# A vision-transformer layer with experts on one core: router ranks placed in the next group's steps, a row-major down projection, and residual additions on GpSimd

## The chip, the cores and the metric

One core of one Trainium2 chip runs the whole kernel in one launch. The metric is the device time of that core in microseconds (us). The engines are TensorE (PE in the profile; PEld is its weight load), VectorE (DVE), ScalarE (ACT), GpSimd (POOL) and SyncE (SP), which issues most DMAs. Each engine works through its own instructions in program order and waits on semaphores.

## The reference, cut to what matters

Images of 128 x 3 x 224 x 224 become 64 patch tokens each and one class token, of 128 numbers. An attention layer and a feed-forward layer with 16 experts (two per token), a shared expert and a last dense block follow, both with residuals:

```python
tokens = einsum('bpi,hi->bph', patches, W) + b        # i = 3*28*28
h = concat([cls, tokens], 1) * pos_embed
x = layernorm(h)                                      # attention over a window of 64 preceding steps
h = h + sigmoid(concat([softmax(x @ x_window) @ x_window, x]) @ W_c)
x = layernorm(h)
g = layer_norm(x) ; gate = softmax((g @ router_w + router_b) / 0.7) ; vals, idx = top_k(gate, 2)
mix = sum_k vals_k * (silu(g @ ew1[idx_k] + eb1[idx_k]) @ ew2[idx_k] + eb2[idx_k])
shared = 0.25 * (silu(g @ sw1 + sb1) @ sw2 + sb2)
moe = mix + shared
ff = silu(layer_norm(moe) @ ff_w1 + ff_b1) @ ff_w2 + ff_b2
return h + (x + moe + ff)
```

## The kernel before

The 8,192 patch tokens are 64 tiles of 128; four tiles make a group (`GT`), so there are 16 groups, and a seventeenth of one tile with all class tokens, which is run first as part of body 0. Three stages follow each other.

**Stage 1, lines 1020 and 1468 and 699** (`body` on VectorE, TensorE and ScalarE, each written out by hand in the order in which that engine is to work; numbered g). The attention part of body g works on group g, its router part (h2, `z`, `gates`, `ranks`, places) on the tokens whose attention body g-1 finished. While group g goes through attention and the router, TensorE computes the patch embedding of group g+1 in between. That embedding is 12 *patch units* of a group, two halves of six: a unit of four columns of the patch is eight f32 matmuls of 256 columns, the last of each half (units 5 and 11) is short, two matmuls. Before a unit runs, ScalarE has to copy its pixels into order (`copy_units`, line 612, called as `high(lo, hi)` for the group ahead and `high_next` for the one after; TensorE's `patch`, line 1383, waits for `xact_ready` of each unit). The tile `xf` has one buffer per unit of a half. VectorE moves the blocks that ScalarE copies from (line 912).

TensorE's steps in a body, each a helper that waits for what it needs: t1 (transposes of the embedding `hF`), `t_th` (transposes of the attention output of the group before), t2 (transposes of the normalised `xh`), `scores`, t3 (transposes of the attention weights `a_bd`), `context`, `t_zz` (transposes of `z`, the router's input), `gates`, the two `w` matmuls (line 1510 and 1513), and between them `ranks`: small bf16 matmuls that count how many earlier tokens chose each expert. `patches(lo, hi)` stands between them. Before, the order is: t1, unit 0, `t_th`, 1 and 2, t2, 3, `scores`, 4 to 7, t3, 8, `context`, `t_zz`, 9, `gates`, 10 and 11, `w`, `ranks`, `w`.

ScalarE's order: unit 4, `take_x` (two copies behind t2), units 5 and 6, `take_s` (the exp of the scores), 7 and 8, `take_a` (behind t3), 9, `take_c`, `take_z` (hT, for `gates`), 10 and 11, `take_r`, `route_b` (the exp of the gates), `take_patch` (hF, for the next t1), unit 0 of the group after, `take_w`, units 1 to 3.

VectorE ends a body with the tail that turns gates into places: sums the exp, adds `base` to the ranks in PSUM, multiplies with the one-hot `oh`, and writes `posg`, which GpSimd's `scatter` (line 853) uses to write the rows of `z` into the experts' lists in DRAM. GpSimd's order is: power for the first norm, power for the second (`rstd`, line 845), eight indirect DMAs for the group before.

**Stage 2** runs 80 tiles of 256 rows through their expert, four per round: SP loads weights and rows, TensorE does `up` (line 1564) and `down` (line 1575), GpSimd scatters the results to `y_tok`. At the end of each round SP also loads the residual of a group back (`r_res`).

**Stage 3** (step3, q) works on 17 groups again. VectorE mixes the two experts' rows and the shared expert's into `moe` (`mix0`, `mix1`, line 1270), takes statistics, `norm` (which also adds `moe` to `r_res`, line 1303), `z_out` (line 985) once GpSimd has done the power, `h4_low` (line 1307), `out3`. TensorE does `ff_up` (line 1603), `t_out3`, `t_z`, `ff_down` (line 1619): the down projection comes out feature-major in bank 4, ScalarE adds its bias (`ff_out`, line 810), and TensorE transposes it into bank 7, where `out3` adds it to the residual. SP stores.

```python
def ff_down(q, nt=GT):
    for c in range(EC):
        pe.wait_ge(u_used, q * EC + c + 1)
        ins = pe.matmul(bank[4][:, 0:nt * P], fw2_t[:, c], ffs[:, c, 0:nt * P], start=c == 0, stop=c == EC - 1)
    ins.then_inc(ffd_done, 1)
```

Of the kernel before, what the change touches and what calls it, by code (L numbers as in the profile page):

```python
# [108 lines left out]
def build(nc, consts, x, tok_w, tok_b, cls_tok, pos, w_c, ln_g, ln_b, r_w, r_b, ew1, eb1, ew2, eb2,  # L109
          sw1, sb1, sw2, sb2, f_g, f_b, fw1, fb1, fw2, fb2, out):  # L110
    with ExitStack() as ctx:
# [25 lines left out]
        sbq = sb("sbq", [P, D])  # L137
        pos_t = sb("pos_t", [P, D])
# [53 lines left out]
        oF = carve(GTOK)  # L192
# [90 lines left out]
        def tiles_of(b, w=D):  # L283
# [33 lines left out]
        dve_step = sem("dve_step")  # L317
# [92 lines left out]
        def _(sp):  # L410
# [112 lines left out]
            for dst, src in ((fw1_t, fw1), (fw2_t, fw2.rearrange("(c p) d -> p c d", p=P))):  # L523
# [3 lines left out]
            with sp.Fori(1, 1 + GROUPS) as i:  # L527
                for n in range(4):
                    expert_loads(i * 4 + n, 4 + n)
                sp.dma_start(r_res[:, bass.ds(i * GTOK - GTOK, GTOK)].rearrange("p (t d) -> p t d", t=GT),  # L530
                             r_dram[:, bass.ds(i * GT - GT, GT)]).then_inc(r_loaded, 16)
# [48 lines left out]
        def _(act):  # L580
# [118 lines left out]
            def body(g, k, h, ahead=2, nt=GT, fill=False):  # L699
# [23 lines left out]
                high(9, 10)  # L723
# [4 lines left out]
                high(10, 12)  # L728
# [79 lines left out]
            def ff_out(q, nt=GT):  # L808
                act.wait_ge(ffd_done, q + 1)
                act.activation(oF[:, 0:nt * P], bank[4][:, 0:nt * P], ACT.Identity, bias=col(V_FB2)).then_inc(oF_ready, 1)  # L810

# [23 lines left out]
        def _(pool):  # L835
# [65 lines left out]
            with pool.Fori(2, GROUPS + 1) as q:  # L901
                norms3(q)


        @block.vector
        def _(dve):
# [112 lines left out]

            def body(r, k, h_, nt=GT, attn=True, ahead=2, fill=False):  # L1020
# [3 lines left out]
                slot = r * nk - nk if nt == GT else PATCH_TILES * TOPK  # L1024
# [113 lines left out]
                dve.wait_ge(gexp_ready, r + 1)  # L1138
                gsm_step = link(dve.tensor_reduce(gsm[:, 0:nt], d18[:, 0:nt, 0:E], AX.X, ALU.add))

                dve.wait_ge(p_done, r + 1)
                base4 = bc(base[:, :].unsqueeze(1), [P, nt, E])
                for s in range(TOPK):
                    ins = dve.tensor_tensor(pp[:, 0:nt, s], p_ps[:, 0:nt], base4, ALU.add)
                pp_step = link(ins)
                settle(gsm_step)
                gsm_step = link(dve.reciprocal(rgsm[:, 0:nt], gsm[:, 0:nt]))
                settle(pp_step)
                link(dve.tensor_tensor(base[:, :], base[:, :], p_ps[:, nt], ALU.add))
                pk = pp[:, 0:nt].rearrange("p t k e -> p (t k) e")  # L1150
                pp_step = link(dve.tensor_tensor(pk, pk, oh[:, 0:nk], ALU.mult))
                settle(gsm_step)
                w_out = w_all[:, bass.ds(slot, nk)].rearrange("p (t k) -> p t k", k=TOPK)
# [220 lines left out]
        def _(pe):  # L1374
# [93 lines left out]
            def body(g, k, h, ahead=True, nt=GT, fill=False):  # L1468
# [11 lines left out]
                if fill:  # L1480
                    sh_up(1)
# [198 lines left out]
```

## Time and profile before

| | |
|---|---|
| median of 3 runs | 981.07 us (980.94 to 986.26) |
| profiled execution | 981.78 us |
| its span, first to last instruction | 979.9 us |
| mean granted TensorE clock | 0.964 of 2.4 GHz |
| TensorE busy | 883.3 us (90% of the span) |
| VectorE, ScalarE, GpSimd busy | 686.3, 578.4, 430.1 us |
| stage 1, to about | 445 us |
| handover with the class group, expert lists, first loads, to about | 515 us |
| stage 2, to about | 800 us |
| stage 3, to the last store | 980 us |

Rows of a profile are read so: an instruction's line in the kernel, engine, operation, output and inputs by the program's names (`region` is the large buffer that most tiles are cut from), count, busy time, and in brackets how long the engine had stood idle before it and whose instruction ended that. Neighbouring instructions of one kind are merged into one row with a count. Matmuls are pipelined: a row's length runs to the end of its last result, so the distance from one row's start to the next is what an instruction costs TensorE.

### The profile page before, as it was taken

The numbers are of one execution on the slowest core, as the hardware profiler recorded it, in microseconds if no ns is written. First come the engines' busy times: TensorE is split into PE (matmuls) and PEld (weight loads), VectorE is DVE, ScalarE is ACT, GpSimd is POOL, SyncE is SP. The second block draws the span as 40 slices with busy tenths as digits, with TensorE's granted clock in tenths as the row PEclk, the third lists the DMA queues.
The fourth block names the chain that finished last, engine by engine and source line by source line (L and its number), as shares of the span: only waits on it lengthen the run. The fifth ranks groups of instructions, "written<-read, shape, count | busy, mean of one in ns | idle before, by whom it ended". The sixth has DMA issues, their size and how long they took to land.

```text
span 979.9 us, 21483 instructions
## 1 busy us (share of the span) xinstructions
PE 883.3 (90%) x5474; PEld 753.4 (77%) x5474; DVE 686.3 (70%) x2305; ACT 578.4 (59%) x1016; POOL 430.1 (44%) x357
## 2 busy tenths in 40 slices
PE   1799999999999999998809999999999968988885
PEld 1677878887888888887609999999999967655553
DVE  8458778787888788877626777677667645677882
ACT  2556667676676666667605655556656544555553
POOL 6012355555555555553533666666666630111110
PEclk9799999999999999999858999999999998999998
DMA  9999999999888889422277888888888732133321
GB/s 225 227 229 215 224 242 252 256 249 236 226 225 223 227 225 228 125 75 89 74 217 244 245 254 250 247 249 246 252 246 248 225 127 68 43 93 93 94 77 39
DMA packets 193770, 186.89 MB, mean 191 GB/s; under 512 B 16397, under 2 KB 168170, under 8 KB 193482
## 3 DMA queue, kind: packets, MB, share of 16 engines
q1 hardware_dynamic: 182064, 165.64, 63.9%
q0 software_dynamic: 9376, 19.42, 5.9%
q10 hardware_dynamic: 2298, 1.46, 0.6%
q8 instruction: 12, 0.20, 0.1%
q14 instruction: 20, 0.16, 0.1%
HBM read 150.42 MB, written 36.04 MB: 190 GB/s over the span
## 4 chain that ended last, share of the span: by engine, by line
PE 55%; issue 19%; DVE 12%; DMA 4%; POOL 4%; SPq 3%; ACT 0%; DVEq 0%; POOLq 0%; ACTq 0%
PE bank L1391 19%; PE bank L1575 13%; PE bank L1564 11%; POOL rstd L845 3%; PE bank L1396 3%; SPq L421 2%; DMA region<-in_x 2%; PE bank L1553 2%; PE bank L1413 1%; PE bank L1427 1%; DVE xh L985 1%; PE bank L1405 1%; DVE region L912 1%; DVE st L976 1%; POOL region L390 1%
## 5 line engine op out<-in xcount | busy, mean ns | idle before, releaser
L1391 PE MATMUL bank<-xf,wp 128*128 128x256 f32 x1280 | 311.8, 390 | 1.5 <-ACT xf L623 1.4
L1391 PEld LDWEIGHTS bank<-xf,wp 128*128 128x128 f32 x1280 | 234.0, 189 | 42.1 <-ACT xf L623 1.7
L845 POOL TENSOR_TENSOR rstd<-var,neghalf 128x4 f32<-128x4 f32 (+2 forms) x51 | 95.1, 1865 | 360.8 <-DVE var L994 149.4
L886 POOL DMA_INDIRECT y_tok<-region,dsti x160 | 169.3, 1058 | 127.2 <-DVE region L1218 91.2
L774 ACT ACTIVATE region<-bank,cols 128x256 f32<-128x256 f32 x320 | 135.1, 478 | 114.8 <-PE bank L1564 112.1
L623 ACT ACTIVATE xf<-region 128x1024 f32<-128x1024 f32 x160 | 174.3, 1134 | 2.7 <-PE bank L1391 2.7
L861 POOL DMA_INDIRECT z_rows<-z,posg x130 | 148.8, 1144 | 37.7 <-issue 37.7
L1575 PE MATMUL bank<-region 128*128 128x128 f32 x1280 | 155.8, 275 | 0.0
L1575 PEld LDWEIGHTS bank<-region 128*128 128x128 f32 x1280 | 149.9, 192 | 0.0
L1564 PE MATMUL bank<-parts 128*128 128x256 f32 x960 | 136.0, 292 | 1.0 <-DVE parts L1227 0.9
L1564 PEld LDWEIGHTS bank<-parts 128*128 128x128 f32 x960 | 121.3, 193 | 2.3 <-issue 1.8
L912 DVE COPY region<-region 32x1792 f32<-32x1792 f32 x96 | 104.5, 1089 | 18.5 <-DMA region<-in_x 15.9
L1232 DVE CAST parts<-region 128x256 fp32r<-128x256 f32 x80 | 23.5, 294 | 58.4 <-ACT region L764 38.3
L1619 PE MATMUL bank<-region 128*128 128x512 f32 (+1 forms) x136 | 58.6, 574 | 0.0
L1227 DVE TENSOR_TENSOR parts<-region,parts 128x512 fp32r<-128x512 f32 x80 | 55.7, 696 | 2.7
L1603 PE MATMUL bank<-parts,wparts 128*128 128x512 f32 (+1 forms) x204 | 54.7, 417 | 0.5 <-DVE region L1016 0.5
L764 ACT ACTIVATE region<-bank,cols 128x256 f32<-128x256 f32 x80 | 45.2, 565 | 7.7 <-PE bank L1553 7.7
L1603 PEld LDWEIGHTS bank<-parts,wparts 128*128 128x128 f32 x204 | 37.5, 188 | 15.1 <-issue 7.7
L1553 PE MATMUL bank<-cst,region 128*128 128x128 f32 x160 | 31.4, 279 | 19.3 <-DMA region<-z_rows 19.3
L795 ACT ACTIVATE region<-bank,cols 128x512 f32<-128x512 f32 (+1 forms) x68 | 45.1, 670 | 3.5 <-PE bank L1603 3.4
L1396 PE MATMUL bank<-cst,region 128*128 128x128 f32 x130 | 21.0, 284 | 24.8 <-DVE region L985 24.4
L1225 DVE CAST parts<-region 128x512 fp32r<-128x512 f32 x80 | 34.3, 429 | 11.5 <-DMA region<-in_L_ffn_ew 10.7
(181 smaller groups left out, 1240.1 us busy)
## 6 DMA issues: line engine op xcount, KB each, us to landing
region<-in_x SPq DMA_DIRECT2D x384, 196.0 KB
region<-in_L_ffn_ew SPq DMA_DIRECT2D x160, 256.0 KB
region<-z_rows SPq DMA_DIRECT2D x80, 130.0 KB
region<-y_tok SPq DMA_DIRECT2D x16, 512.0 KB, 5.9
out<-region SPq DMA_DIRECT2D x65, 64.0 KB
ht_dram<-hT SPq DMA_DIRECT2D x16, 256.0 KB, 4.6
r_dram<-rr SPq DMA_DIRECT2D x16, 256.0 KB, 3.2
region<-ht_dram SPq DMA_DIRECT2D x16, 256.0 KB, 3.0
```

Source lines behind the costliest of these rows:

```text
L623: ins = act.activation(xquad[i].rearrange("p q t j -> p t q j"), src[:, :, 4 * i:4 * i + 4].rearrange("p t (q j) -> p t q j", j=2), ACT.Copy)
L774: act.activation(ehT[n % 2][:, c], bank[1 + c][:, 0:EROWS], ACT.Silu, bias=bias[c])\
L845: pool.tensor_tensor(dst, var, neghalf[:, 0:var.shape[1]], ALU.pow).then_inc(ready, 1)
L861: pool.indirect_dma_start(z_rows, bass.IndirectOffsetOnAxis(posg[k][:, n:n + 1], 0), z[k][:, t], None).then_inc(z_free[k], 16)
L886: pool.indirect_dma_start(y_tok, bass.IndirectOffsetOnAxis(dsti[n % 2][:, i:i + 1], 0), yout[n % 2][:, i], None).then_inc(y_free[n % 2], 16)
L912: dve.tensor_copy(dst, src).then_inc(block_moved, 1)
L1227: dve.tensor_tensor(w1l[n % 2], w1b[n % 4], w1h[n % 2], ALU.subtract).then_inc(w1l_ready, 1)
L1391: ins = pe.matmul(out_cols, wp[:, s], cols_in, start=s == 0, stop=s == MAIN - 1)
L1564: ins = pe.matmul(bank[1 + c][:, 0:EROWS], w[n % 2][:, c * P:(c + 1) * P], v[n % 2], start=i == 0, stop=i == len(terms) - 1)
L1575: ins = pe.matmul(bank[5 + n % 2][:, i * P:(i + 1) * P], ehT[n % 2][:, c, i * P:(i + 1) * P], w2b[n % 4][:, c], start=c == 0, stop=c == EC ...
L1603: ins = pe.matmul(dst, w[:, c * P:(c + 1) * P], v[:, 0:nt * P], start=i == 0, stop=i == len(terms) - 1)
L1619: ins = pe.matmul(bank[4][:, 0:nt * P], fw2_t[:, c], ffs[:, c, 0:nt * P], start=c == 0, stop=c == EC - 1)
```

## The change

1. **Ranks and places.** TensorE's `ranks(g)` moves from between the `w` matmuls of body g to body g+1, behind unit 0 and ahead of `t_th`. VectorE's tail becomes a function `place`, with a semaphore `place_step` of its own, called in the next body between the `xh` normalisation and h2. Body 0 keeps both at its end.
2. **Patch units.** Behind it, one more patch unit stands ahead of t2, and every later one is taken one place earlier; ScalarE copies unit 10 ahead of `take_c`.
3. **Row-major down projection.** `ff_down` makes `ffs` the stationary operand and `fw2` the moving one, 16 f32 matmuls of 128 columns into bank 4 or 7 by turns. `ff_out`, `t_out3` and the tile `oF` go. The bias `fb2` is loaded to all partitions (`fbq`) and added to the residual by VectorE in stage 2 (`fb2_rows`, once a round); SP loads the residual at the start of a round instead of its end.
4. **Residual additions.** The addition of `moe` to `r_res` goes from VectorE's `norm` to GpSimd, behind the power of the same group; `mix0`, which overwrites `moe`, waits for it.

```diff
 # ScalarE, body
                 take_a(g)
-                high(9, 10)
+                high(9, 11)
 ...
                 take_c(g)
                 take_z(g, k, h, nt)
-                high(10, 12)
+                high(11, 12)
 # GpSimd
-            def norms3(q):
+            def norms3(q, nt=GT):
                 rstd(var4_ready, q + 1, rstd1[:, :], var1[:, :], rstd4_ready)
+                res = r_res[:, bass.ds(q * GTOK, nt * D)].rearrange("p (t d) -> p t d", t=nt)
+                pool.tensor_tensor(res, res, moe[:, 0:nt], ALU.add).then_inc(res_ready, 1)
 # VectorE, body: the tail of 14 operations, from wait_ge(gexp_ready) to posg, becomes place(r, k, nt)
                     normalise(xh, h[k], mv, rstd1, GT).then_inc(xh_ready, 1)
+                if not (isinstance(r, int) and r <= 1):
+                    place(r - 1, 1 - k)
                 dve.wait_ge(t4_done, r + 1)
 # VectorE, stage 2
+            def fb2_rows(g, nt=GT):
+                dve.wait_ge(r_loaded, g * 16 + 16)
+                res = r_res[:, bass.ds(g * GTOK, nt * D)].rearrange("p (t d) -> p t d", t=nt)
+                dve.tensor_tensor(res, res, bc(fbq[:, :].unsqueeze(1), [P, nt, D]), ALU.add)
 # VectorE, stage 3
                     dve.wait_ge(z4_ready, q)
+                    dve.wait_ge(res_ready, q)
 ...
                 dve.tensor_scalar(var1[:, 0:nt], mv[:, 0:nt, 1], EPS, None, ALU.add).then_inc(var4_ready, 1)
-                res = r_res[:, bass.ds(q * GTOK, nt * D)].rearrange("p (t d) -> p t d", t=nt)
-                dve.tensor_tensor(res, res, moe[:, 0:nt], ALU.add).then_inc(dve_step3, 1)
 ...
-            def out3(q, nt=GT):
-                dve.wait_ge(tout3_done, q + 1)
+            def out3(q, k, nt=GT):
+                dve.wait_ge(res_ready, q + 1)
+                dve.wait_ge(ffd_done, q + 1)
                 res = r_res[:, bass.ds(q * GTOK, nt * D)].rearrange("p (t d) -> p t d", t=nt)
-                dve.tensor_tensor(res, tiles_of(7)[:, 0:nt], res, ALU.add).then_inc(out_ready, 1)
+                dve.tensor_tensor(res, tiles_of(FFD_BANK[k])[:, 0:nt], res, ALU.add).then_inc(out_ready, 1)
 # TensorE, body
                 patches(0, 1)
+                if not (isinstance(g, int) and g <= 1):
+                    ranks(g - 1)
                 t_th(g, nt)
-                patches(1, 3)
+                patches(1, 4)
 ...
-                patches(3, 4)
+                patches(4, 5)
                 scores(g)
-                patches(4, 8)
+                patches(5, 9)
 ...
-                patches(8, 9)
+                patches(9, 10)
                 context(g)
                 t_zz(g, k, nt)
-                patches(9, 10)
+                patches(10, 11)
                 gates(g, k, nt)
-                patches(10, 12)
+                patches(11, 12)
                 pe.matmul(w_ps[:, :], wc[:, 1], xT[:, :], start=True, stop=False)
-                ranks(g, nt)
+                if isinstance(g, int) and g == 0:
+                    ranks(0, nt)
 # TensorE, stage 3
+                    for t in range(nt):
+                        ins = pe.matmul(bank[FFD_BANK[k]][:, t * P:(t + 1) * P], ffs[:, c, t * P:(t + 1) * P], fw2_t[:, c],
+                                        start=c == 0 and t == 0, stop=c == EC - 1 and t == nt - 1)
```

## Rows read from the trace of the kernel before

**Rows 1.** Busy time by stretch: PE, PEld, DVE, ACT, POOL, clock, DMA, GB/s

```profile
108.64:396.95 288.31, 285.24 (x1519) 234.04 (x1518) 232.76 (x848) 196.23 (x276) 153.70 (x111) 1.00 0.90 235
...
520.00:796.00 276.00, 274.32 (x2383) 273.11 (x2382) 188.84 (x552) 162.84 (x415) 168.32 (x159) 1.00 0.82 236
...
838.78:954.62 115.84, 102.60 (x394) 64.53 (x393) 91.68 (x336) 69.17 (x100) 20.04 (x15) 1.00 0.29 84
```

**Rows 2.** In order of time, TensorE in one group of stage 1 (start, us)

```profile
243.19 0.66 PE L1396 MATMUL bank<-cst,xh 128*128 128x128 f32 x4 [0.43 <-DVE xh L985]
...
245.49 1.05 PE L1405 MATMUL bank<-xs,fm 128*128 128x128 f32 x8
246.38 1.97 PE L1391 MATMUL bank<-xf,wp 128*128 128x256 f32 x8
248.18 0.59 PE L1391 MATMUL bank<-xlast,wp 128*128 128x256 f32 x2
...
252.66 1.97 PE L1391 MATMUL bank<-xf,wp 128*128 128x256 f32 x8
...
257.60 0.96 PE L1427 MATMUL bank<-rw,hT 128*128 128x16 f32 x8
...
262.68 0.60 PE L1396 MATMUL bank<-cst,fm 128*128 128x128 f32 x4
...
265.36 3.77 PE L1391 MATMUL bank<-xf,wp 128*128 128x256 f32 x16
```

**Rows 3.** In order of time, ScalarE in the same group

```profile
248.72 2.17 ACT L623 ACTIVATE xf<-region 128x1024 f32<-128x1024 f32 x2
252.85 0.60 ACT L664 ACTIVATE fm<-bank 128x512 f32<-128x512 f32 x1 [1.97 <-PE bank L1396]
253.35 1.13 ACT L623 ACTIVATE xf<-region 128x1024 f32<-128x1024 f32 x1
...
260.45 0.26 ACT L660 ACTIVATE d<-d 128x72 f32<-128x72 f32 x1 [0.52 <-DVE d L1126]
260.92 0.69 ACT L631 ACTIVATE fm<-bank,cols 128x512 f32<-128x512 f32 x1 [0.20 <-PE bank L1391]
261.50 1.13 ACT L623 ACTIVATE xf<-region 128x1024 f32<-128x1024 f32 x1
```

**Rows 4.** In order of time, TensorE between stage 1 and stage 2

```profile
447.73 2.00 PE L1453 MATMUL bank<-parts,wparts 128*128 128x512 f32 x6 [2.02 <-DVE parts L1008]
...
472.39 0.20 PE L1433 MATMUL bank<-m,pref 128*128 128x64 bf16 x1 [1.61 <-DVE m L1133]
```

**Rows 5.** In order of time, the loop of stage 3 in one group

```profile
863.44 0.69 DVE L1303 TENSOR_TENSOR region<-region 128x512 f32 x1
863.55 1.45 POOL L845 TENSOR_TENSOR rstd<-var,neghalf 128x4 f32<-128x4 f32 x1 [6.84 <-DVE var L1301]
...
865.04 1.12 DVE L985 TENSOR_SCALAR region<-region,mv,rstd 128x128 f32<-128x128 f32 x4 [0.90 <-POOL rstd L845]
...
866.21 0.66 PE L1396 MATMUL bank<-cst,region 128*128 128x128 f32 x4 [1.02 <-DVE region L985]
...
868.38 0.69 DVE L1307 TENSOR_TENSOR parts<-region,parts 128x512 fp32r<-128x512 f32 x1 [0.58 <-ACT parts L801]
```

**Rows 6.** In order of time, VectorE and GpSimd side by side or alone

```profile
10.32 1.34 DVE L925 COPY zeros<-cst 128x4 f32<-128x4 f32 x1
...
19.05 1.58 POOL L390 MEMSET region<- 32x1792 f32 x1 [5.56 <-PE bank L1380]
...
81.50 1.01 POOL L845 TENSOR_TENSOR rstd<-var,neghalf 128x4 f32<-128x4 f32 x1 [17.98 <-DVE var L994]
...
480.55 1.27 DVE L985 TENSOR_SCALAR z<-h,mv,rstd 128x128 f32<-128x128 f32 x4 [1.79 <-POOL rstd L845]
```

**Rows 7.** Busy time by stretch, as in rows 1, behind the wait at 447.73

```profile
448.00:452.00 4.00, 4.00 (x14) 3.23 (x13) 1.53 (x6) 2.73 (x5) 0.00 (x0) 0.60 0.75 261
```

**Rows 8.** In order of time, VectorE's last operation

```profile
971.51 0.29 DVE L1319 TENSOR_TENSOR region<-bank,region 128x128 f32<-128x128 f32 x1 [0.99 <-PE bank L1396]
```

More of the change, by code:

```diff
@@ L137, in build @@
         sbq = sb("sbq", [P, D])
+        fbq = sb("fbq", [P, D])
         pos_t = sb("pos_t", [P, D])
@@ L1018, in sh_rows, with place, link, settle @@
                    .then_inc(shr_ready, 1)
+            def place(r, k, nt=GT):
+                m = [0]
+                nk = nt * TOPK
+                slot = r * nk - nk if nt == GT else PATCH_TILES * TOPK
+                def link(ins):
+                    m[0] += 1
+                    ins.then_inc(place_step, 1)
+                    return m[0]
+                def settle(n):
+                    dve.wait_ge(place_step, r * P_STEPS + n)
+                dve.wait_ge(gexp_ready, r + 1)
+                gsm_step = link(dve.tensor_reduce(gsm[:, 0:nt], d18[:, 0:nt, 0:E], AX.X, ALU.add))
+                dve.wait_ge(p_done, r + 1)
+                base4 = bc(base[:, :].unsqueeze(1), [P, nt, E])
+                for s in range(TOPK):
+                    ins = dve.tensor_tensor(pp[:, 0:nt, s], p_ps[:, 0:nt], base4, ALU.add)
+                pp_step = link(ins)
+                settle(gsm_step)
+                gsm_step = link(dve.reciprocal(rgsm[:, 0:nt], gsm[:, 0:nt]))
+                settle(pp_step)
+                link(dve.tensor_tensor(base[:, :], base[:, :], p_ps[:, nt], ALU.add))
+                pk = pp[:, 0:nt].rearrange("p t k e -> p (t k) e")
+                pp_step = link(dve.tensor_tensor(pk, pk, oh[:, 0:nk], ALU.mult))
+                settle(gsm_step)
+                w_out = w_all[:, bass.ds(slot, nk)].rearrange("p (t k) -> p t k", k=TOPK)
+                dve.tensor_tensor(w_out, d18[:, 0:nt, E:E + TOPK], bc(rgsm[:, 0:nt].unsqueeze(2), [P, nt, TOPK]), ALU.mult)
+                settle(pp_step)
+                settle(link(dve.tensor_reduce(posf[:, 0:nk], pk, AX.X, ALU.add)))
+                dve.tensor_copy(posg[k][:, 0:nk], posf[:, 0:nk]).then_inc(pos_ready, 1)
+                assert m[0] == P_STEPS, m[0]
             def body(r, k, h_, nt=GT, attn=True, ahead=2, fill=False):
@@ L1137, in body @@
                     sh_rows(5)
[L1138 to L1153, printed above, removed]
-                dve.tensor_tensor(w_out, d18[:, 0:nt, E:E + TOPK], bc(rgsm[:, 0:nt].unsqueeze(2), [P, nt, TOPK]), ALU.mult)
-                settle(pp_step)
-                settle(link(dve.tensor_reduce(posf[:, 0:nk], pk, AX.X, ALU.add)))
-                dve.tensor_copy(posg[k][:, 0:nk], posf[:, 0:nk]).then_inc(pos_ready, 1)
                 assert m[0] == A_STEPS * attn + R_STEPS, m[0]
+                if isinstance(r, int) and r == 0:
+                    place(0, k, nt)
             for g, u in ((0, 1), (1, 0)):
@@ L1163, in _ @@
             body(0, 0, 0, nt=1)
-            groups(dve, 1, GROUPS - 3, body)
-            one(body, GROUPS - 3)
+            one(body, 1)
+            groups(dve, 2, GROUPS - 2, body)
             body(GROUPS - 2, 0, GROUPS // 2 - 1, ahead=1)
@@ L1327, in step3 @@
                 if out:
-                    out3(q - 1, out)
+                    out3(q - 1, 1 - k, out)
                 if m2:
@@ L1369, in _ @@
             step3(GROUPS, 0, GROUPS // 2, m1=0, m2=0)
-            out3(GROUPS, 1)
+            out3(GROUPS, 0, 1)
         @block.tensor
@@ L1526, in _ @@
             body(0, 0, 0, nt=1)
-            groups(pe, 1, GROUPS - 1, body)
+            one(body, 1)
+            groups(pe, 2, GROUPS - 2, body)
+            one(body, GROUPS - 2)
             body(GROUPS - 1, 1, GROUPS // 2 - 1, ahead=False, fill=True)
+            ranks(GROUPS - 1)
             t_th(GROUPS)
@@ L1639, in _, with step3 @@
             pe.wait_ge(shr_ready, GROUPS + 1)
-            def step3(q, k, h, out=True, z1=GT, now=GT):
+            def step3(q, k, h, z1=GT, now=GT):
                 ff_up(q, now)
-                if out:
-                    t_out3(q - 1)
                 if z1:
                     t_z(q + 1, z1)
-                ff_down(q, now)
-            step3(0, 0, 0, out=False)
+                ff_down(q, k, now)
+            step3(0, 0, 0)
             groups(pe, 1, GROUPS - 1, step3)
```

53 lines of the change are left out of this document (26 added, 27 removed).

## Prediction, made before the changed kernel was run

> **What bounds the kernel now.** I read the busy time of each engine by stretch first, then one period of each stage in order of time, then the waits. In stage 1 (patch embedding, attention, router) eleven groups take 288.31 us, 26.21 each, and TensorE is busy for 285.24 of them at full granted clock [rows 1]. In stage 2 (experts) TensorE is busy for 274 of 276 us; VectorE has 87 us to spare [rows 1]. In stage 3 fourteen groups take 115.84 us, 8.27 each, and TensorE is busy for only 102.60 [rows 1]: something else sets that period.
>
> *Stage 1.* TensorE's order holds: from one xh transpose (243.19) to the 16 matmuls at 265.36 are 22.17 us, those 16 take 3.60 (8 take 1.80: 246.38 to 248.18), so the work of a group is 25.77 and its waits average 0.44 [rows 2]. A patch unit can only run once ScalarE has copied it, and ScalarE works in program order: the copy of units 7 and 8 stands behind the exp of the scores (starts 248.72), that of unit 9 behind `take_a` (starts 253.35) [rows 3].
>
> *Stage 3.* The period is a loop: VectorE's variance, GpSimd's power, VectorE's `z_out`, TensorE's `t_z`, ScalarE's two copies, `h4_low`, then the mix and its statistics. GpSimd's power starts 0.11 after the residual addition and takes 1.45; `z_out` follows 0.04 behind it; TensorE had waited 1.02 for it; `h4_low` had waited 0.58 for ScalarE [rows 5].
>
> **Part by part.**
>
> *Patch units one place earlier.* The moved `ranks` cost the same in either place, some 0.16 us. What matters is that TensorE now takes units 1 to 3 before the xh transposes, 4 before the scores, 5 to 8 before the a transposes, 9 before the context, 10 before the gates; ScalarE's order moves only unit 10 (ahead of `take_c`). The 0.44 of waiting on xh goes, since 1.80 of matmul now covers it. In exchange, by TensorE's pace [rows 2] against the moments at which ScalarE finishes [rows 3]:
> - Unit 7. Its copy ends at 248.72 + 1.13 = 249.85, 4.36 behind the start of the scores (245.49). TensorE needs it after scores 0.89, the short unit 5 (0.43) and unit 6 (1.80), at 3.12. It waits 1.24 and some 0.04 of hand-over: 1.28. Before, a full unit more stood there, unit 4. VectorE cannot close this: score mask, maximum and exp are latency behind the scores themselves.
> - Unit 9. Its copy is issued behind `take_a`, which waits for the a transposes. It ends at 253.35 + 1.13 = 254.48; TensorE is ready at 252.66 [rows 2, 3]. Wait with hand-over: 1.89. Before, unit 8 stood there, copied ahead of `take_a`.
> - t1. ScalarE does the gate's exp (2.85 behind the start of the gates, 260.45 to 257.60) ahead of `take_patch`: 0.26 and 0.69, so the next group's t1 can start 3.83 behind the gates. TensorE arrives earlier: today's 5.08 (257.60 to 262.68) less unit 10 and the ranks, 3.12. Wait 0.71.
> - Unit 0 of the group after. Its copy starts 0.11 before `take_patch` ends (261.50 to 261.61) and takes 1.13; TensorE arrives 0.49 after. Wait 0.61.
>
> Sum 4.49, less 0.44: **+4.05 a group**, period 30.3. The order of both engines is fixed, so none of the four can be hidden by starting earlier; later events (xh, `z`, hT) had slack of over a microsecond and get more. `place` (14 small VectorE operations, some 1.4 us) goes between xh and h2; what queues behind it is h2, var2, GpSimd's second power and the scatter of the group before, and the scores come 1.8 us later than before relative to t1, so it stays covered; uncovered it would cost its 1.4 a group. The scatter's positions come a quarter of a period later, but GpSimd already issued them behind the second power.
>
> Groups 1 to 13 pay it in full: 52.7. Group 0, with one tile, pays the waits of units 7, 9 and 0: about +3.3. In group 14 units 7 and 9 wait (+2.7), but `place` no longer stands ahead of the shared weights, for which TensorE waited 2.02; in group 15 `place` comes in front of h2 (+1.5 at worst) and the wait of 1.61 for m2 ahead of the last `w` matmul goes [rows 4]. Together I take +0.5 (from -3 to +4). **Stage 1: +56.5.**
>
> *Stage 2.* VectorE adds `fb2` to the residual 17 times at 0.69 (the size of its stage-3 addition) in 87 us of idle time [rows 1, 5]; SP's load of that residual only moves from the end of one four-tile round to the start of the next. Nothing; 12 if TensorE had no slack at all.
>
> *Stage 3, row-major `ff_down`.* Same number of columns: 32 matmuls of 128 for 8 of 512, at 0.225 for 256 [rows 2] 3.6 us both ways. `t_out3` and ScalarE's `ff_out` go, but neither is in the loop: TensorE waits 1.02 in each period already [rows 5]. It saves at the end only: the last `out3` waited 0.99 behind the output's bias and transpose [rows 8], and two `t_out3` of 0.44 go: -1.9.
>
> *Stage 3, GpSimd's residual addition.* Two effects on the loop. First a gain: the power of four columns takes 1.01 when VectorE is idle [rows 6] and 1.45 beside VectorE's residual addition [rows 5], that is 0.87 behind its end: -0.42. Second, the new GpSimd addition starts as `z_out` does. The rows show the two engines shutting each other out: a VectorE copy of four columns took 1.34 us, until a GpSimd memset had ended, and four `z` operations beside a GpSimd instruction took 1.27 where they take 1.12 [rows 5, 6]. No row has the addition. Below it is one stream of 512 at the memset's rate (1.58 for 1,792): 0.45. Above, three such streams and the whole 1.01 of a power as start: 2.4. I take three streams, 1.3, nearest to VectorE's own two-input form. It would start some 0.2 behind the power (as the instruction beside `z` did), get in after the first `z_out` operation, and hold the other three until 1.5; they need 0.86: `z_out` ends at 2.36 instead of 1.16. +1.2 - 0.42 = **+0.78 a group**, 15 groups: +11.7 (0.45: +0.3 each; 2.4: +1.9 each). `mix0` waits for the addition but stands later still.
>
> The Trainium skill, "SBUF — State Buffer", section "SBUF: two separate sides", says that GpSimd and those VectorE instructions that use the shared pair lock it for a whole instruction, whoever starts first; the trace agrees in the 1.34. "GPSIMD Engine Reference", section "3.1 Elementwise — side-by-side cycle accounting", has 4,497 ns for an addition of 2,048 elements; an estimate from that page is 1.12 for 512, which would make the step +0.6 a group and the total 1046. No run here shows it yet.
>
> **Sum.** 56.5 + 0 + 11.7 - 1.9 = +66.3, on the profiled execution's 981.8 (its span of 979.9 and 1.9 around): 1048. The median of the runs shown, 981.07, is 0.7 lower, so 1047.4; I say 1048.
>
> **Rivals.**
> - *No collision in stage 3.* `z_out` keeps its place and GpSimd adds behind it: only the -0.42 is left, -6.3. Against: the 1.27 and the 1.34 [rows 6]. Time 1048 - 18 = 1030. Chance 0.15.
> - *The clock falls in stage 1.* After the wait of 2.02 [rows 4] the granted clock was at its lower level (1.2 GHz) for most of 448 to 452, mean 0.60 [rows 7]; the new wait of 1.89 stands beside transposes, much like that one. In stage 3 waits of 1.02 left it at 1.00 [rows 1, 5]. A fall costs 4.00 x 0.40 = 1.6. One in each of 14 groups: +22, 1070; in a third of them, +7, which is inside my own range. Chance of ten falls or more: 0.13.
> - *Only the two waits forced by the scores and a, 7 and 9,* since ScalarE or VectorE catches up elsewhere: 14 x 1.32 less, 1029. Against: the gates' exp is as fixed as the others. Chance 0.05.
> - *Faster: the waits are free because TensorE isn't what paces stage 1.* The DMA share there is 0.90 [rows 1]; if the image loads set the 26.21, TensorE's waits only replace others. Then stage 1 gives 0 and at the handover -3, stage 3 without collision -6.3, the end -1.9: 971. It decides if the period without waits is under 26.2 less 4.5, that is if TensorE's busy rows overstate its work by 4 us. Against: its starts follow each other at the matmuls' own distance [rows 2]. Chance 0.04.
>
> **How the numbers follow.** Forecast 0.63. Its own range, by the addition's bounds, the handover and a few clock falls, is 1036 to 1066. The range goes down to the no-collision case and up to the falls: 1028 to 1070. Measurement tells about 1% from no change here. Faster by over 1%: 0.04; within 1%: 0.02; slower: 0.94.
>
> **What would show it.** In the changed profile: stage-1 periods of 30.3, with TensorE waiting about 1.3 and 1.9 for ScalarE's xf copies twice in each group, 0.7 for its hF and 0.6 for unit 0, and none for xh; in stage 3 the power at 1.01, the GpSimd addition at 1.3, `z_out` spread over 2.2, a period of 9.05. It is wrong if unit 9's copy is found ahead of `take_a`, or stage-1 periods stay near 26.2.

## The result, and the profile after

| | before | after |
|---|---|---|
| median | 982.01 us (978.92 to 986.26, 10 runs) | 1049.59 us (1048.08 to 1050.62, 10 runs) |
| ratio | | 1.0683, 95% interval 1.0664 to 1.0702 |
| span of the profiled execution | 979.9 us | 1049.1 us |
| mean granted TensorE clock | 0.964 | 0.971 |

The changed kernel is slower by 67.6 us; 1048 was forecast. (The median of before is over more runs here than in the table ahead of the prediction.) Line numbers from here on are those of the changed kernel. The busy time by stretch of the changed kernel, twelve groups of stage 1 and fourteen of stage 3; columns as in [rows 1]:

```profile
115.23:480.21 364.98, 320.30 (x1659) 255.17 (x1658) 252.46 (x925) 211.05 (x302) 173.02 (x120) 1.00 0.71 191
901.54:1024.75 123.21, 98.65 (x677) 86.73 (x676) 95.80 (x321) 59.32 (x85) 31.53 (x28) 1.00 0.27 79
```

A group of stage 1 takes 364.98 / 12 = 30.41 (26.21 in [rows 1]), and TensorE, busy for nearly all of a group before, now stands idle for 45 of 365 us at full clock. The DMA share fell from 0.90 to 0.71, so it is not the loads that set this pace. A group of stage 3 takes 8.80 (8.27). TensorE in one group of stage 1, in order of time, beside [rows 2]:

```profile
276.49 1.97 PE L1423 MATMUL bank<-xf,wp 128*128 128x256 f32 x8
279.55 3.87 PE L1423 MATMUL bank<-xf,wp 128*128 128x256 f32 x16 [1.09 <-ACT xf L625]
283.26 0.60 PE L1428 MATMUL bank<-cst,a_bd 128*128 128x128 f32 x4
285.58 2.07 PE L1423 MATMUL bank<-xf,wp 128*128 128x256 f32 x8 [1.72 <-ACT xf L625]
...
292.80 1.02 PE L1548 MATMUL bank<-fm,wc 128*128 128x512 f32 x2
294.35 0.66 PE L1428 MATMUL bank<-cst,fm 128*128 128x128 f32 x4 [0.53 <-ACT fm L633]
295.38 2.07 PE L1423 MATMUL bank<-xf,wp 128*128 128x256 f32 x8 [0.38 <-ACT xf L625]
...
303.33 0.60 PE L1428 MATMUL bank<-cst,xh 128*128 128x128 f32 x4
```

Four waits for ScalarE, in the places forecast, and none for `xh` any more. The costliest group on the profile's page says the same of the whole run (before, its idle time was 1.5):

```profile
L1423 PE MATMUL bank<-xf,wp 128*128 128x256 f32 x1280 | 312.9, 393 | 48.5 <-ACT xf L625 48.5
```

ScalarE in the same group, beside [rows 3]. The copy of units 7 and 8 begins behind the exp (L658); that of units 9 and 10 behind `take_a` (L666), ahead of which ScalarE stood idle 3.39 us, time enough for the copy that TensorE then waits for:

```profile
278.06 0.42 ACT L658 ACTIVATE s_t<-s_t 128x256 f32<-128x256 f32 x1 [1.81 <-DVE s_t L1115]
278.39 2.12 ACT L625 ACTIVATE xf<-region 128x1024 f32<-128x1024 f32 x2
283.90 0.60 ACT L666 ACTIVATE fm<-bank 128x512 f32<-128x512 f32 x1 [3.39 <-PE bank L1428]
284.39 2.13 ACT L625 ACTIVATE xf<-region 128x1024 f32<-128x1024 f32 x2
```

The loop of stage 3, beside [rows 5]:

```profile
936.75 1.01 POOL L842 TENSOR_TENSOR rstd<-var,neghalf 128x4 f32<-128x4 f32 x1 [6.55 <-DVE var L1335]
937.74 1.26 POOL L896 TENSOR_TENSOR region<-region 128x512 f32 x1
937.80 2.06 DVE L985 TENSOR_SCALAR region<-region,mv,rstd 128x128 f32<-128x128 f32 x4 [1.13 <-POOL rstd L842]
939.91 0.66 PE L1428 MATMUL bank<-cst,region 128*128 128x128 f32 x4 [1.83 <-DVE region L985]
```

The power is down from 1.45 to 1.01; `z_out` is spread over 2.06 instead of 1.12 and ends 0.86 behind the addition's end (939.00), about the length of three of its four operations (0.84).

**Where the 69.2 us of span went**, by matching events of both traces:

| stretch | before | after | difference |
|---|---|---|---|
| to the first group's power | 56.74 | 57.34 | +0.6 |
| first power to third (groups 0 and 1) | 51.90 | 57.89 | +6.0 |
| twelve groups of stage 1 | 314.28 | 364.98 | +50.7 |
| from there to the third `t_in` of stage 2, TensorE's transposes of a tile's rows (the handover) | 94.73 | 98.96 | +4.2 |
| stage 2, to stage 3's first power | 292.46 | 293.18 | +0.7 |
| to the loop of stage 3 | 28.67 | 29.19 | +0.5 |
| fourteen groups of stage 3 | 115.84 | 123.21 | +7.4 |
| the end | 25.3 | 24.4 | -0.9 |

### The profile page after: what moved, and what is told of

The parts are those of the page before. It is cut to its first block and busy times, and to the rows that moved or that the text cites. A ratio compares the mean times of both kernels' runs of the same rounds, so it can differ in the third digit from the quotient of the medians.

```text
span 1049.1 us, 22056 instructions
## 1 busy us (share of the span) xinstructions
PE 885.7 (84%) x5793; PEld 776.0 (74%) x5793; DVE 698.3 (67%) x2305; ACT 562.7 (54%) x999; POOL 447.1 (43%) x374
## 5 line engine op out<-in xcount | busy, mean ns | idle before, releaser
L842 POOL TENSOR_TENSOR rstd<-var,neghalf 128x4 f32<-128x4 f32 (+2 forms) x51 | 89.4, 1753 | 409.6 <-DVE var L994 187.9
L883 POOL DMA_INDIRECT y_tok<-region,dsti x160 | 166.3, 1039 | 131.4 <-DVE region L1239 97.6
L858 POOL DMA_INDIRECT z_rows<-z,posg x130 | 154.2, 1186 | 38.8 <-issue 38.8
L1613 PE MATMUL bank<-region 128*128 128x128 f32 x1280 | 155.8, 275 | 0.0
L1613 PEld LDWEIGHTS bank<-region 128*128 128x128 f32 x1280 | 149.9, 192 | 0.0
L1153 DVE TENSOR_TENSOR lg<-bank,rb 128x64 f32<-128x64 f32 (+1 forms) x17 | 3.8, 222 | 96.9 <-PE bank L1459 96.9
L1660 PE MATMUL bank<-region 128*128 128x128 f32 x520 | 60.9, 275 | 0.0
L1660 PEld LDWEIGHTS bank<-region 128*128 128x128 f32 x520 | 59.4, 192 | 0.1
L1641 PE MATMUL bank<-parts,wparts 128*128 128x512 f32 (+1 forms) x204 | 49.5, 391 | 0.5 <-DVE region L1016 0.5
L1591 PE MATMUL bank<-cst,region 128*128 128x128 f32 x160 | 31.4, 279 | 19.8 <-DMA region<-z_rows 19.8
L985 DVE TENSOR_SCALAR region<-region,mv,rstd 128x128 f32<-128x128 f32 x65 | 33.4, 573 | 19.2 <-POOL rstd L842 19.2
```

What stands on the lines that cost most here:

```text
L842: pool.tensor_tensor(dst, var, neghalf[:, 0:var.shape[1]], ALU.pow).then_inc(ready, 1)
L858: pool.indirect_dma_start(z_rows, bass.IndirectOffsetOnAxis(posg[k][:, n:n + 1], 0), z[k][:, t], None).then_inc(z_free[k], 16)
L883: pool.indirect_dma_start(y_tok, bass.IndirectOffsetOnAxis(dsti[n % 2][:, i:i + 1], 0), yout[n % 2][:, i], None).then_inc(y_free[n % 2], 16)
L1613: ins = pe.matmul(bank[5 + n % 2][:, i * P:(i + 1) * P], ehT[n % 2][:, c, i * P:(i + 1) * P], w2b[n % 4][:, c], start=c == 0, stop=c == EC ...
L1641: ins = pe.matmul(dst, w[:, c * P:(c + 1) * P], v[:, 0:nt * P], start=i == 0, stop=i == len(terms) - 1)
L1660: ins = pe.matmul(bank[FFD_BANK[k]][:, t * P:(t + 1) * P], ffs[:, c, t * P:(t + 1) * P], fw2_t[:, c], start=c == 0 and t == 0, stop=c == E ...
```

## Experiments

Four questions: do ScalarE's four waits make up stage 1's loss, is moving ranks and place free, what holds `z_out`, and does anything in stage 2 cost.

### ScalarE's order, one copy after the other

```diff
 # e2_u9, on the changed kernel
-                high(7, 9)
+                high(7, 10)
                 take_a(g)
-                high(9, 11)
+                high(10, 11)
 # e3_u9u7, further
-                high(5, 7)
+                high(5, 8)
                 take_s(g)
-                high(7, 10)
+                high(8, 10)
 # e4_order, further
-                route_b(g, nt)
                 if ahead:
                     take_patch(g + 1)
                 high_next(0, 1)
+                route_b(g, nt)
                 take_w(g + 1)
```

> The changed kernel with ScalarE's copy of unit 9 ahead of take_a. Theory: of the four waits only the one for unit 9 goes (1.9 a group): period 28.5, time about 1049.6 - 14 x 1.9 = 1023. The waits of 1.3 (unit 7), 0.7 (hF) and 0.6 (unit 0) stay as they are. Rival (ScalarE is late as a whole, so what is not waited here is waited at the next copy): period stays at 30.0 or above, time above 1044.

> As e2_u9, and the copy of unit 7 ahead of the exp of the scores. Theory: a further 1.3 a group, period 27.2, time about 1005. Rival: the exp now comes up to 1.1 later, a and its transposes are late, and TensorE waits for a_bd instead: period 28 or more, time above 1015.

> As e3_u9u7, and the next group's take_patch and its unit 0 ahead of the gates' exp. Theory: the waits of 0.7 at t1 and 0.6 at unit 0 go too, and with no wait for xh the period is TensorE's own work, 25.8, which is 0.4 below that of the kernel before: time about 1049.6 - 14 x 4.6 = 985. Rival: TensorE still waits for hF, because its copy takes 0.67 behind the last patch unit whatever stands ahead: period 26.3 to 26.5, time about 993.

| | time, us | ratio to before, 95% interval | stage-1 group |
|---|---|---|---|
| changed | 1049.59 | 1.0683 (1.0664 to 1.0702) | 30.41 |
| e2_u9 | 1020.0 | 1.0375 (1.0324 to 1.0426) | 28.44 |
| e3_u9u7 | 1002.2 | 1.0194 (1.0143 to 1.0244) | 27.07 |
| e4_order | 986.3 | 1.0027 (1.0005 to 1.0049) | 25.92 |

All three came out as their theories said (28.5, 27.2 and 25.8 a group). Each step takes away just its wait: 1.97, 1.37 and 1.15 a group. The idle rows of TensorE in e2_u9, and then in e3_u9u7, over one group:

```profile
236.98 3.87 PE L1423 MATMUL bank<-xf,wp 128*128 128x256 f32 x16 [1.09 <-ACT xf L625]
249.80 0.66 PE L1428 MATMUL bank<-cst,fm 128*128 128x128 f32 x4 [0.53 <-ACT fm L633]
250.83 2.07 PE L1423 MATMUL bank<-xf,wp 128*128 128x256 f32 x8 [0.38 <-ACT xf L625]
```

```profile
241.28 0.66 PE L1428 MATMUL bank<-cst,fm 128*128 128x128 f32 x4 [0.53 <-ACT fm L633]
242.32 2.07 PE L1423 MATMUL bank<-xf,wp 128*128 128x256 f32 x8 [0.38 <-ACT xf L625]
```

In e4_order no row of TensorE between 140 and 420 us shows idle time; by the starts of its rows, 0.19 is left ahead of the `a_bd` transposes (24 matmuls from 245.75 at 0.225 end at 251.16, the transposes start at 251.35). That leaves 25.73 of work, where 25.77 was worked out. The rival "ScalarE is late as a whole" is out: the same copies, put ahead of the steps in which it waits for others, are on time. The 63 us between the changed kernel and e4_order are the order of ScalarE's queue and nothing else. Not all of it is won in the twelve groups: the handover in the table above, 98.96 in the changed kernel, takes 96.16, 95.30 and 94.62 in e2_u9, e3_u9u7 and e4_order, and took 94.73 before.

### The old unit boundaries, with ranks and place moved

```diff
 # e1_bounds: TensorE's and ScalarE's unit numbers as before the change
-                patches(1, 4)
+                patches(1, 3)
 ...
-                patches(11, 12)
+                patches(10, 12)
```

> The changed kernel with the patch-unit boundaries of the kernel before in TensorE's and ScalarE's order (3, 4, 8, 9, 10, 12 instead of 4, 5, 9, 10, 11, 12); ranks and place stay in the next group's steps. Theory (the four waits for ScalarE's copies come from the boundaries, and nothing of stage 1's loss from ranks and place): stage-1 period from 30.4 back to 26.2, TensorE's waits for xf units under 0.1 each, and the time about 1049.6 - 14 x 4.2 = 991. Rival (moving ranks and place itself costs, since place stands ahead of h2): the period stays above 27.5, a wait on xh or scores shows, time above 1010.

Measured: 998.97 us, ratio 1.0147 (1.0098 to 1.0195), 26.70 a group. Neither number was right: the four waits go, but a new one of 0.43 stands in every group, for unit 7's copy. TensorE, then VectorE, where `place` runs from 249.93 to 251.26 and so puts h2 and the score mask behind it (L1112) 1.33 later:

```profile
252.61 1.05 PE L1437 MATMUL bank<-xs,fm 128*128 128x128 f32 x8
...
258.12 2.07 PE L1423 MATMUL bank<-xf,wp 128*128 128x256 f32 x8 [0.43 <-ACT xf L625]
```

```profile
249.93 0.21 DVE L1036 TENSOR_REDUCE gsm<-d 128x4 f32<-128x64 f32 x1
...
251.26 0.69 DVE L1097 SCALAR_TENSOR_TENSOR h<-bank,h 128x512 f32<-128x512 f32 x1
...
254.81 0.86 DVE L1112 TENSOR_TENSOR s_t<-bank,cst 64x256 f32<-64x256 f32 x2
```

The mask starts 2.20 behind the scores, where before it was 1.10 (246.59 by VectorE's trace, to 245.49 in [rows 2]). By the starts of TensorE's rows this costs 0.59 at unit 7 (255.73 + 1.80 to 258.12), 0.11 in the matmuls behind the wait, and 0.28 at the `a_bd` transposes (260.03 to 260.31): 0.98, and 25.73 + 0.98 = 26.71. The 0.44 for `xh` is gone here too, since VectorE no longer has the tail to do when t1 comes; so the net is 26.70 - 26.21 = 0.49 a group. (The 1.0147 holds more than that: e1_bounds also has the change's stage 3, which by itself is at 1.0083, see g1_stage3.) In the changed kernel `place` is covered: VectorE has stood idle 1.09 when the scores come.

```profile
276.26 0.86 DVE L1112 TENSOR_TENSOR s_t<-bank,cst 64x256 f32<-64x256 f32 x2 [1.09 <-PE bank L1437]
```

### The new boundaries, with ranks and place unmoved

```diff
 # g2_units, on the kernel before: patches and high as in e4_order; ranks stays between the two w matmuls
-                patches(10, 12)
+                patches(11, 12)
                 pe.matmul(w_ps[:, :], wc[:, 1], xT[:, :], start=True, stop=False)
                 ranks(g, nt)
```

> The kernel before with the shifted patch-unit boundaries and ScalarE's order of e4_order, but ranks and place where they were, ranks ahead of the w matmul. Theory (moving ranks is what lets the boundaries shift): m2 is ready 3.5 behind the start of the gates, and with one unit less between them TensorE comes to ranks at 2.1, so it waits some 1.35 for m2 in each group: period 25.75 + 1.35 = 27.1, time about 981 + 14 x 0.9 = 993. Rival (ranks' place is indifferent): period 25.8, no wait for m2, time 976.

Measured: 994.0 us, ratio 1.0126 (1.0086 to 1.0166), 27.10 a group, as the theory said. TensorE in g2_units:

```profile
265.61 1.02 PE L1510 MATMUL bank<-fm,wc 128*128 128x512 f32 x2
267.83 0.20 PE L1433 MATMUL bank<-m,pref 128*128 128x64 bf16 x1 [1.20 <-DVE m L1133]
```

From the first `w` matmul (0.86 of it) to the ranks 1.36 are lost in each group. Moving ranks is thus what lets the boundaries shift, and the shift is what covers `place`; each alone costs (27.10 and 26.70 a group against 26.21), and both together pay only with the third part that the change lacks, ScalarE's order (25.92).

### What holds z_out

```diff
 # e5_dve_norm, on the changed kernel: GpSimd's addition goes, VectorE adds ahead of z_out
                 dve.tensor_scalar(var1[:, 0:nt], mv[:, 0:nt, 1], EPS, None, ALU.add).then_inc(var4_ready, 1)
+                dve.tensor_tensor(res, res, moe[:, 0:nt], ALU.add).then_inc(res_ready, 1)
 # e6_dve_behind: the same line behind z_out
                 normalise(z4, moe, mv, rstd1, nt).then_inc(z4_ready, 1)
+                dve.tensor_tensor(res, res, moe[:, 0:nt], ALU.add).then_inc(res_ready, 1)
 # e7_one_tile: GpSimd's addition over one tile
-                pool.tensor_tensor(res, res, moe[:, 0:nt], ALU.add).then_inc(res_ready, 1)
+                pool.tensor_tensor(res, res, moe[:, 0], ALU.add).then_inc(res_ready, 1)
 # g4_pool_late: GpSimd's addition waits for z_out
+                pool.wait_ge(z4_ready, q + 1)
                 pool.tensor_tensor(res, res, moe[:, 0:nt], ALU.add).then_inc(res_ready, 1)
```

> The changed kernel with stage 3's residual addition back on VectorE, between var4 and z_out; row-major ff_down and stage 1 as changed. Theory (the whole loss of stage 3 is GpSimd's addition shutting z_out out): z_out back at 1.12, power back at 1.45, period 8.80 to 8.27, time 1049.6 - 15 x 0.53 = 1042. Rival (the row-major down projection on the two banks costs part of it): period 8.5 or more.

> The residual addition on VectorE too, but behind z_out. Theory: power 1.01 and z_out 1.12, both at their undisturbed length; the addition of 0.69 now stands ahead of h4_low, which had waited 0.58 for ScalarE, so 0.1 of it shows: period 8.27 - 0.44 + 0.1 = 7.9, time 1049.6 - 15 x 0.9 = 1036. Rival (VectorE's queue is full, what stands in it anywhere counts): period 8.27 or above, time 1042.

> The changed kernel in which GpSimd adds one tile of the four (the other three tiles' residual addition is left out of the output). Theory (z_out is held for as long as GpSimd's addition lasts): addition 0.45 instead of 1.26, z_out 1.2 to 1.5 instead of 2.06, period 8.1 to 8.3, time about 1041. Rival (z_out is slow for another reason, as the semaphore traffic or moe being read by both): z_out stays at 1.8 or more and the period at 8.6 to 8.8.

> The changed kernel with GpSimd's addition behind z_out: it waits for z4_ready. Theory (one engine holds the other out for the length of its instruction): z_out is back at 1.12; now out3 and mix0 on VectorE stand against the addition, and mix0 waits for it anyway: mix0 starts 1.3 to 2.0 behind z_out where in e6_dve_behind it starts 1.1 behind, period 8.0 to 8.7, time 1038 to 1048. Rival (only z_out's form of instruction is held out, VectorE's other work runs beside it freely): mix0 starts at 1.3, period 8.0.

| | time, us | ratio, 95% interval | group | power | GpSimd's addition | z_out |
|---|---|---|---|---|---|---|
| changed | 1049.59 | 1.0683 | 8.80 | 1.01 | 1.26 | 2.06 |
| e5_dve_norm | 1040.4 | 1.0625 (1.0597 to 1.0653) | 8.27 | 1.43 | none | 1.11 |
| e6_dve_behind | 1035.1 | 1.0550 (1.0520 to 1.0580) | 7.85 | 1.01 | none | 1.12 |
| e7_one_tile | 1036.2 | 1.0567 (1.0543 to 1.0591) | 7.98 | 1.01 | 0.45 | 1.25 |
| g4_pool_late | 1042.4 | 1.0615 (1.0580 to 1.0649) | 8.47 | 1.01 | 1.28, behind | 1.11 |

The loop of e7_one_tile, whose output lacks the residual of three tiles in four:

```profile
931.42 1.01 POOL L842 TENSOR_TENSOR rstd<-var,neghalf 128x4 f32<-128x4 f32 x1 [6.54 <-DVE var L1335]
932.41 0.45 POOL L896 TENSOR_TENSOR region<-region 128x128 f32 x1
932.48 1.25 DVE L985 TENSOR_SCALAR region<-region,mv,rstd 128x128 f32<-128x128 f32 x4 [1.13 <-POOL rstd L842]
```

With an addition 0.81 shorter (0.45 for 1.26) `z_out` is 0.81 shorter (1.25 for 2.06), and the group 0.82 (7.98 for 8.80): the addition is paid one for one, less what the first `z_out` operation covers. (Its group of 7.98 lies below the 8.1 to 8.3 expected, its `z_out` within the 1.2 to 1.5.) That is one engine held out for the whole instruction of the other: in both kernels `z_out` ends 0.86 or 0.87 behind the addition's end, the length of three of its four operations, as if none of the three had gone forward beside it, which a general slowing by traffic would not give. The Trainium skill's page "SBUF — State Buffer", section "SBUF: two separate sides", describes such a lock of the port pair that VectorE and GpSimd share; this pair of runs agrees.

e5_dve_norm shows the other half: with VectorE's addition beside it the power takes 1.43, without it 1.01. Its group is back at the 8.27 of the kernel before although its down projection is row-major, so that part of the change costs and gains nothing in the loop, and its rival is out. And e6_dve_behind collects both: the addition stands where neither the power nor `z_out` is beside it.

g4_pool_late has its group within the range that its theory gave, but the mechanism behind the first 0.4 is the rival's:

```profile
932.42 1.11 DVE L986 TENSOR_SCALAR region<-region,mv,rstd 128x128 f32<-128x128 f32 x4 [1.13 <-POOL rstd L842]
933.45 0.68 DVE L1352 TENSOR_TENSOR region<-bank,region 128x512 f32 x1
933.73 1.28 POOL L897 TENSOR_TENSOR region<-region 128x512 f32 x1 [1.35 <-DVE region L986]
935.38 1.14 DVE L1304 SCALAR_TENSOR_TENSOR region<-region,w_all 128x128 f32<-128x128 f32 x4 [1.25 <-POOL region L897]
```

`out3` (L1352, PSUM and one SBUF input) and the addition overlap by 0.40 and neither is longer than elsewhere (0.68, 1.28). What is lost is `mix0`'s own wait for the addition: it starts 1.85 behind `z_out`'s end, where in e6_dve_behind it starts 1.12 behind.

### Stage 3 and stage 2 without stage 1's part

g1_stage3 is the kernel before with parts 3 and 4 of the change, as the change's diff has them, and stage 1 untouched. g3_behind moves one line:

```diff
 # g3_behind, on the kernel before: out of norm, behind z_out
-                dve.tensor_tensor(res, res, moe[:, 0:nt], ALU.add).then_inc(dve_step3, 1)
 ...
                 normalise(z4, moe, mv, rstd1, nt).then_inc(z4_ready, 1)
+                dve.tensor_tensor(res, res, moe[:, 0:nt], ALU.add).then_inc(dve_step3, 1)
                 step_of(q, 3)
```

> Stage 1 of the kernel before, with everything of the change behind it: the row-major down projection, fb2 added to the residual in stage 2, GpSimd's residual addition. Theory (the parts are independent): period of stage 3 8.80, 14 x 0.53 = +7.4, the end -0.9, stage 2 within its own scatter of about 1: time 981 to 990, centre 988. Rival (fb2's additions and the moved load cost something in stage 2, since the changed kernel is 1.5 us longer there): 990 or more, with a wait of TensorE for VectorE in stage 2's rows.

> The kernel before with nothing but VectorE's residual addition of stage 3 moved behind z_out. Theory: as in e6_dve_behind, power 1.45 to 1.01, period 8.27 to 7.9, time 981 - 15 x 0.4 = 975. Rival (the transposes of the output, which that kernel has in TensorE's order and the other not, fill the gap): period 8.1 or above, time 979.

g1_stage3: 990.3 us, ratio 1.0083 (1.0054 to 1.0111), a group of stage 3 at 8.79. Its time lies on the edge between the two readings. Its stage 2 took 293.98, and TensorE does wait there once for VectorE:

```profile
728.39 1.69 PE L1575 MATMUL bank<-parts 128*128 128x256 f32 x12 [1.14 <-DVE parts L1237]
```

But g3_behind and g2_units, in which stage 2 is untouched, have the same single wait (0.57 and 1.19), and in the changed kernel VectorE stood idle 2.92 just ahead of it for the stores of `y_tok`, not behind `fb2_rows`:

```profile
786.41 0.16 DVE L1236 TENSOR_TENSOR dsti<-dstf,cst 128x2 uint32<-128x2 f32 x1 [2.92 <-DMA y_tok<-region,dsti]
...
787.95 1.33 PE L1602 MATMUL bank<-parts 128*128 128x256 f32 x9 [1.40 <-DVE parts L1258]
```

Stage 2 took 291.9 to 293.2 in three profiles without the stage-2 edits and 292.1 to 295.0 in eleven with them, on average 0.5 more. That is within the spread of either set; a cost under a microsecond can't be excluded.

g3_behind: 979.9 us, ratio 0.9977 (0.9957 to 0.9997), where 975 was expected. The group fell from 8.27 to 8.06, not to 7.9. In that kernel VectorE waits for its own addition ahead of `out3`, which has no such idle time in e6_dve_behind:

```profile
901.29 0.69 DVE L1319 TENSOR_TENSOR region<-bank,region 128x512 f32 x1 [0.26 <-DVE region L1313]
```

That is enough for the 0.21 by which its group is above 7.85; whether the output's transposes have a share in it, as the rival says, wasn't tried apart.

### The two orders together

> ScalarE's order of e4_order with VectorE's addition behind z_out of e6_dve_behind, on the changed kernel. Theory: the two parts add up: 1049.6 - 14 x 4.6 - 15 x 0.9 = 972, 1% under the kernel before. Rival: stage 1 gains less (hF's copy still waited for), then 979, no difference to the kernel before.

e8_best is e4_order with the addition of e6_dve_behind: 968.95 us, ratio 0.9885 (0.9864 to 0.9906), 1.2% under the kernel before. The two parts add up; it came out 3 us below the 972 expected. Eleven groups of stage 1 take 285.10, 25.92 each, and fourteen of stage 3 7.84 each; TensorE is busy for all of the first stretch:

```profile
134.35:419.45 285.10, 284.81 (x1520) 234.14 (x1519) 232.15 (x848) 195.35 (x276) 153.69 (x110) 1.00 0.85 228
832.97:942.79 109.82, 98.64 (x677) 86.71 (x676) 90.63 (x335) 59.25 (x85) 14.10 (x14) 1.00 0.29 88
```

## Why the prediction was right, point by point

The forecast was +66.3; the traces differ by 69.2.

- **The four waits: right.** From one row's start to the next, less what the row costs, unit 7 waits 1.26 (1.28 forecast), unit 9 1.88 (1.89), t1 0.69 (0.71), unit 0 0.59 (0.61): 4.42, and the 0.44 for `xh` is gone. The group grew by 4.20, not 4.05. The rest is in the rows themselves: eight matmuls behind a wait take 1.91 from start to start (285.58 to 287.49) where they take 1.80 otherwise, so a wait ahead of such matmuls costs about 0.1 more than its length. e2, e3 and e4 show it: the first two steps are 1.97 and 1.37 for waits of 1.88 and 1.26. The third is 1.15 for 1.28 (0.69 and 0.59), as 0.19 comes back at the `a_bd` transposes. Over twelve groups it made 50.7 for 48.6. (Two of the forecast's four numbers are a little more than the terms shown with them: unit 9's give 1.82 and the hand-over of 0.04, 1.86, and unit 0's 0.53 and 0.04, 0.57.)
- **place covered: right here, and for the reason given.** The prediction set its price, uncovered, at its 1.4 a group. e1_bounds uncovers it: 0.98, from which the 0.44 for `xh` is to be taken. What stood in the prediction as slack held for the changed order only. (In the trace `place` is nine VectorE operations, not 14, and takes 1.33.)
- **The first groups: forecast 3.3 + 4.05 = 7.35, measured 6.0,** and that number is weak. See the last section.
- **Groups 14, 15 and the handover: +0.5 forecast, +4.2 measured, the largest miss.** The miss stands ahead of the shared weights. From the last of the twelve groups' powers to their first matmul it is 28.85 us (480.21 to 509.06) where it was 24.81 (422.92 to 447.73): +4.04. Units 7, 9 and 0 are waited for there too (1.26, 1.84 and 0.59 by the rows' starts, and 0.1 behind each; the forecast counts unit 0's with the group before, so 0.7 of the miss is only where the stretches are cut), and the wait of 2.02 that was to go is now 2.36. VectorE, without the tail, does come to the shared weights 3.47 behind the start of the gates instead of 5.52; but TensorE has unit 10 and the ranks less to do behind its gates, also 2.05, and waits 0.34 longer than before, as VectorE in turn waits 0.30 for ScalarE's `parts`. That is the term of the sum that was wrong: it took away VectorE's share of the wait and not the TensorE work that had covered part of it. TensorE's rows:

```profile
509.06 1.62 PE L1485 MATMUL bank<-parts,wparts 128*128 128x512 f32 x6 [2.36 <-DVE parts L1008]
516.19 0.66 PE L1428 MATMUL bank<-cst,xh 128*128 128x128 f32 x4 [1.25 <-DVE xh L985]
...
534.27 0.20 PE L1465 MATMUL bank<-m,pref 128*128 128x64 bf16 x1 [0.76 <-DVE m L1171]
541.66 0.74 PE L1428 MATMUL bank<-cst,z 128*128 128x128 f32 x4 [2.02 <-DVE z L985]
```

  From the shared weights to the last ranks it is 40.06 us for 40.27 before, -0.2 where +1.5 - 1.61 was forecast, but not for the forecast's reason alone. The wait for m2 fell from 1.61 to 0.76, a wait of 2.02 for `z` is new in the class group (about 1 us of it is `place`, which VectorE does ahead of h2 until 536.13, when h2's input had been there since 535.08), and the granted clock fell once on this way where it had fallen twice before (last section). e4_order and e8_best have the same waits here (2.02, 1.25, 0.76, 2.01), and yet their handover takes 94.62 and 93.73 for the 94.73 before: the +4.2 goes with ScalarE's order, as the waits in the groups do. The stretch has a scatter of its own of some 3 us (92.45 in g1_stage3 and 95.80 in g3_behind, with stage 1 as before; 97.21 to 98.96 in the five profiles with the changed one).
- **Stage 2 at nothing: right as far as can be seen.**
- **GpSimd's addition: right in mechanism, too large in size.** +0.78 a group forecast, +0.53 measured. The power fell by 0.44 as worked out (0.42), and the addition took 1.26 (1.3). What was wrong is its start. It was put 0.2 behind the power, after the one row with another instruction beside `z`; it starts 0.02 before the power's stamped end and 0.06 ahead of `z_out`, so `z_out` ends 0.94 later instead of 1.2. 14 x 0.25 = 3.5 of the 3.8 too much. The length, 1.26, is nearer to the 1.3 taken than to the other estimate given with it, 1.12 (whose total is 1045 by the same sum, not 1046). And the lower bound, +0.3 at an addition of 0.45, left out the 0.42 that it gains: it is -0.1, and e7_one_tile, with just that addition, has 7.98 for 8.27.
- **The end: -1.9 forecast, -0.9 measured.** From the last power to the end it is 17.1 for 18.6, so 1.5 gained; the group before it gives 0.6 back, being one more with GpSimd's addition.
- **The rivals.** None came. No collision (1030): refuted by the 2.06 and by e7_one_tile. The clock falling in stage 1 (1070): it is at 1.00 throughout, the idle times of 1.72 included. Only two waits (1029): all four are there. Faster, since DMA sets the pace (971): refuted by the result, though it holds in the first two groups.

The 66.3 came near the 69.2 partly because errors cancel: the handover, stage 1's twelve groups, the end, stage 2 and the start were 3.7, 2.1, 1.0, 0.7 and 0.6 too low, the first two groups and stage 3 1.4 and 3.8 too high. To that extent the total was luck, and the four waits were not luck.

## What to carry to other kernels

When one engine's work is moved a step earlier, the queue of the engine that feeds it has to be moved with it: here a copy issued behind a step that itself waits for the consumer (behind `take_a`, behind the exp) cost 1.9 and 1.3 us a group, and three moves within ScalarE's order took the same change from 6.8% slower to 0.3%. A wait can be worked out to a few hundredths from the consumer's pace and the producer's finish in the trace of before; add a tenth, as measured here for eight matmuls behind a wait. An operation given to an idle GpSimd is not free where VectorE's next operation is on the path: here it was paid one for one, and the same addition on VectorE itself, one step later, was 0.95 us a group cheaper.

## What was not expected of the hardware

**The first two groups depend on the image loads.** From the first to the third power of stage 1 the unchanged stage 1 took 51.90, 54.89 and 56.07 us in the profiles of before, g1_stage3 and g3_behind, but all five profiles with the changed stage 1 took 57.89 to 57.93. VectorE's rows in before and in g3_behind:

```profile
71.39 2.20 DVE L912 COPY region<-region 32x1792 f32<-32x1792 f32 x2 [1.93 <-DMA region<-in_x]
```

```profile
75.52 2.21 DVE L912 COPY region<-region 32x1792 f32<-32x1792 f32 x2 [6.95 <-DMA region<-in_x]
```

VectorE starts that copy 4 us later in one execution than in the other, and the image load is what it waits for; the slower order seems to absorb that, as its five equal values say. So the 6.0 in the table above is 1.8 to 6.0 by which profile of the old stage 1 one takes, and runs of the kernel before spread over 7.3 us, those of the changed one over 2.5.

**The granted clock.** Before, its mean was 0.60 in 448 to 452, behind the wait of 2.02 [rows 7], and it fell once more behind the wait of 1.61 at 472.39 [rows 4]:

```profile
474.00:478.00 4.00, 3.31 (x10) 2.41 (x10) 2.19 (x7) 2.25 (x3) 0.00 (x0) 0.50 0.00 0
```

In the changed kernel an idle time of 1.72 in each group, between busy stretches, left it at 1.00, and so did the 2.36 at 509.06; behind the wait of 2.02 at 541.66 it was at 0.64, the lower level (1.2 GHz) for most of the stretch:

```profile
509.00:513.00 4.00, 3.94 (x27) 3.22 (x28) 2.18 (x7) 3.66 (x6) 0.00 (x0) 1.00 0.72 250
...
541.00:545.00 4.00, 3.34 (x18) 3.34 (x19) 1.42 (x7) 2.48 (x6) 3.09 (x4) 0.64 0.31 104
```

The fall costs TensorE time: the 16 matmuls at 542.19 take 3.38 to the next row's start, where 16 of the same kind took 1.79 at 528.95. The length of one wait does not tell whether the clock falls: waits of 1.61, 2.02 and 2.02 gave a fall, one of 2.36 none, and in e4_order the 2.02 ahead of the shared weights, at 443.42, none either (1.00 from 442 to 448). What else decides it was not tried.
